# Exact three-part bf16 messages in the scatter of a Gaussian graph layer

**Trace summary.** How to read it: one execution, slowest core, us unless ns; L and a number is a source line. 1 busy time by engine, 2 the same in 40 slices (tenths; PEclk the granted TensorE clock), 3 DMA queues, 4 the chain that set the end, 5 groups by cost and what they waited for, 6 DMA issues and landing times. The chain is left out here.

```text
span 8901.1 us, 93531 instructions
## 1 busy us (share of the span) xinstructions
PE 4994.5 (56%) x31067; PEld 3560.9 (40%) x31067; DVE 3984.7 (45%) x6900; ACT 1693.4 (19%) x2813; POOL 4470.9 (50%) x4320
## 2 busy tenths in 40 slices
PE   4444448399711111014999986689999144444443
PEld 4444436255411111003777763345555133333332
DVE  6555557344312222113666642167776244444433
ACT  1111101155400000002555540000000022211211
POOL 3777740200277777651000002377777377777774
PEclk9999996556555555556999998899999577777766
DMA  4222200122233333792111116711111111111175
GB/s 76 76 70 76 76 25 22 37 96 96 90 77 80 77 80 77 59 55 51 46 42 41 41 57 248 280 40 36 37 37 34 18 17 18 18 17 17 17 15 14
DMA packets 564706, 531.87 MB, mean 60 GB/s; under 512 B 405867, under 2 KB 482060, under 8 KB 559513
## 3 DMA queue, kind: packets, MB, share of 16 engines
q0 software_dynamic: 137696, 130.26, 14.3%
q1 hardware_dynamic: 365604, 377.15, 13.8%
q10 hardware_dynamic: 61344, 23.69, 1.1%
HBM read 410.17 MB, written 120.99 MB: 60 GB/s over the span
## 5 line engine op out<-in xcount | busy, mean ns | idle before, releaser
L922 POOL DMA_INDIRECT at_far<-att_table,at_rec x1184 | 1149.3, 971 | 1110.5 <-DMA at_rec<-rec_r 751.1
L1448 POOL DMA_INDIRECT p_far<-table,p_rec x1184 | 1337.5, 1130 | 405.5 <-issue 360.3
L1349 PE MATMUL p_ps_outer<-p_spread,p_basis 64*125 64x256 f32 (+2 forms) x9472 | 1328.9, 367 | 179.7 <-DVE p_spread L1297 175.8
L1349 PEld LDWEIGHTS p_ps_outer<-p_spread,p_basis 64*125 64x125 f32 (+2 forms) x9472 | 1130.2, 184 | 384.7 <-issue 215.0
L1401 ACT COPY p_outer<-p_ps_outer 125x512 f32<-125x512 f32 x1776 | 929.4, 718 | 985.0 <-PE p_ps_outer L1349 979.6
L2005 PE MATMUL g_l_ps_sum<-g_l_row,g_l_of 128*128 128x400 f32 x3224 | 1084.7, 500 | 19.1 <-DVE g_l_of L1959 19.1
L523 POOL DMA_INDIRECT rec_r<-so_r_rec,so_r_place x806 | 835.1, 1036 | 245.5 <-issue 245.5
L1935 POOL DMA_INDIRECT g_l_got<-table,g_l_index x806 | 834.2, 1035 | 245.7 <-issue 245.7
L1359 PE MATMUL p_ps_out<-p_outer,p_w 125*64 125x256 f32 (+2 forms) x7474 | 786.9, 388 | 98.1 <-ACT p_outer L1401 57.9
L2005 PEld LDWEIGHTS g_l_ps_sum<-g_l_row,g_l_of 128*128 128x128 f32 x3224 | 613.3, 190 | 491.1 <-DVE g_l_of L1959 20.3
L1766 POOL DMA_INDIRECT g_l_rows<-table,chunk_node x74 | 70.7, 955 | 1262.0 <-issue 1262.0
(11 more groups left out here) (437 smaller groups left out, 6105.2 us busy)
## 6 DMA issues: line engine op xcount, KB each, us to landing
adjacent<-ad_by_chunk SPq DMA_DIRECT2D x74, 800.0 KB, 3.3
g_l_counts<-adjacent SPq DMA_DIRECT2D x74, 800.0 KB, 6.7
g_l1d_counts<-adjacent SPq DMA_DIRECT2D x74, 800.0 KB, 6.7
so_r_row<-pad_src SPq DMA_DIRECT2D x62, 832.0 KB, 6.2
far<-at_far SPq DMA_DIRECT2D x37, 1024.0 KB
p_far<-far SPq DMA_DIRECT2D x37, 1024.0 KB, 4.9
so_r_low<-pad_lo_src SPq DMA_DIRECT2D x62, 416.0 KB, 4.7
at_far<-att_table,at_rec POOLq DMA_INDIRECT x1184
```

Source lines behind the costliest of these rows:

```text
L922: pool.indirect_dma_start(out=far[b][:, t, :], out_offset=None, in_=g.att_table[:, :], in_offset=bass.IndirectOffsetOnAxis(ap=rec[b][:, t, ...
L1349: last = self.nc.tensor.matmul(to.rearrange("k f c -> k (f c)"), basis[part, t % self.HT, :], rows[part, t % self.XT, :, :].rearrange("p f ...
L1448: pool.indirect_dma_start(out=sl.far[b][:, t, :], out_offset=None, in_=table[:, :], in_offset=bass.IndirectOffsetOnAxis(ap=sl.rec[b][:, t, ...
```

**Starting point.**

| | us |
|---|---|
| median of 3 runs | 8909.63 (8908.48 to 8914.97) |
| the profiled execution | 8903.0 |
| its span | 8901.1 |
| PE busy in the span | 4994.5 (56%) |
| DVE busy | 3984.7 (45%) |
| POOL busy | 4470.9 (50%) |
| ACT busy | 1693.4 (19%) |
| the changed stage, first to last product | 1084.2 (5822.6 to 6906.8) |

**Computes.**

```python
diff = edge_vectors[:, None, :] - mu[None, :, :]
gauss = jnp.exp(-0.5 * jnp.sum(diff * diff / (EPS + sigma[None] ** 2), axis=-1))   # [E, 3]
xj = x[src] @ g                                                                   # [E, 96]
msg = jnp.sum(xj.reshape(e, k, cout) * gauss[:, :, None], axis=1)                 # [E, 32]
summed = jax.ops.segment_sum(msg, dst, num_segments=n)
count = jax.ops.segment_sum(jnp.ones((e,), x.dtype), dst, num_segments=n)
out = summed / jnp.maximum(count, 1.0)[:, None]
return out + x @ root + bias
```

**Change tried.** The mixed messages are split into three bf16 parts: a cast, what is left of the message, a cast of that, and so on. Placing them is now four multiplications, one for each place, over all three parts. One-hots, placed messages and the zeros that open and close the sums are in bf16. Each tile has six products in bf16 in place of two in fp32. TensorE's first product now waits for the first messages and no longer for the iota.

```diff
         iota_i, iota = sb("iota_i", [P, WIDE], I32), sb("iota", [P, WIDE])
-        zero = sb("zero", [P, P])
...
         mixed = sb("mixed", [P, HB, F])
-        of4 = [sb(f"of4{b}", [P, HB, 4, F]) for b in two]
-        row1 = [sb(f"row1{b}", [P, HB, WIDE]) for b in two]
+        parts = sb("parts", [P, HB, 3, F], BF16)
+        of4 = [sb(f"of4{b}", [P, HB, 3, 4, F], BF16) for b in two]
+        row1 = [sb(f"row1{b}", [P, HB, WIDE], BF16) for b in two]
...
                     ch.step(nc.vector.tensor_add(mixed[:], mixed[:], rows3[:, :, 2, :]))
-                    b4 = [P, HB, 4, F]
-                    nc.vector.tensor_mul(of4[b][:], mixed[:].unsqueeze(2).to_broadcast(b4),
-                                         g.edge_of4[:, cols, :].unsqueeze(3).to_broadcast(b4)).then_inc(ready, 1)
+
+                    ch.step(nc.vector.tensor_copy(parts[:, :, 0, :], mixed[:]))
+                    ch.step(nc.vector.tensor_sub(mixed[:], mixed[:], parts[:, :, 0, :]))
+                    ch.step(nc.vector.tensor_copy(parts[:, :, 1, :], mixed[:]))
+                    ch.step(nc.vector.tensor_sub(mixed[:], mixed[:], parts[:, :, 1, :]))
+                    ch.step(nc.vector.tensor_copy(parts[:, :, 2, :], mixed[:]))
+                    b4 = [P, HB, 3, F]
+                    for k in range(4):
+                        last = nc.vector.tensor_mul(of4[b][:, :, :, k, :], parts[:],
+                                                    g.edge_of4[:, cols, k].unsqueeze(2).unsqueeze(3).to_broadcast(b4))
+                    last.then_inc(ready, 1)
...
-                pe.wait_ge(mixes, 1)
+                pe.wait_ge(ready, 1)
                 for k in two:
-                    nc.tensor.matmul(ps_sum[k][:], zero[:], iota[:, 0:COLS], start=True, stop=False)
+                    nc.tensor.matmul(ps_sum[k][:], g.zero_bf[:], row1[0][:, 0, 0:COLS], start=True, stop=False)
...
                         for j in range(HB):
-                            for k in two:
-                                last = nc.tensor.matmul(ps_sum[k][:], of4[b][:, j, :, :].rearrange("p k f -> p (k f)"),
-                                                        row1[b][:, j, k * COLS:(k + 1) * COLS], start=False, stop=False)
+                            for part in range(3):
+                                for k in two:
+                                    last = nc.tensor.matmul(ps_sum[k][:], of4[b][:, j, part, :, :].rearrange("p k f -> p (k f)"),
+                                                            row1[b][:, j, k * COLS:(k + 1) * COLS], start=False, stop=False)
```

More of the change, by code:

```diff
@@ L1921, in stage_messages @@
         gathered = [rows_sem(nc, f"{name}_gathered{b}") for b in two]
-        iotas, steps, indexed, mixes, ready, summed, all_in, copied, turned, out, stored, taken = (
-            sem(n) for n in ("iotas", "steps", "indexed", "mixes", "ready", "summed", "all_in", "copied", "turned", "out", "stored", "taken"))
+        iotas, steps, indexed, ready, summed, all_in, copied, turned, out, stored, taken = (
+            sem(n) for n in ("iotas", "steps", "indexed", "ready", "summed", "all_in", "copied", "turned", "out", "stored", "taken"))
         with nc.Block() as block:
@@ L1957, in mix @@
                     ch.step(nc.vector.tensor_add(mixed[:], mixed[:], rows3[:, :, 2, :]))
-                    b4 = [P, HB, 4, F]
-                    nc.vector.tensor_mul(of4[b][:], mixed[:].unsqueeze(2).to_broadcast(b4),
-                                         g.edge_of4[:, cols, :].unsqueeze(3).to_broadcast(b4)).then_inc(ready, 1)
+                    ch.step(nc.vector.tensor_copy(parts[:, :, 0, :], mixed[:]))
[8 more added lines that the diff above has]
+                    last.then_inc(ready, 1)
                 for b in two:
                     index_of(b, b)
-                ch.put(nc.vector.memset(zero[:], 0.0))
                 dve.wait_ge(iotas, 1)
                 ch.step(nc.vector.tensor_copy(iota[:], iota_i[:]))
-                dve.sem_inc(mixes, 1)
                 for b in two:
@@ L2003, in _ @@
                         for j in range(HB):
-                            for k in two:
-                                last = nc.tensor.matmul(ps_sum[k][:], of4[b][:, j, :, :].rearrange("p k f -> p (k f)"),
-                                                        row1[b][:, j, k * COLS:(k + 1) * COLS], start=False, stop=False)
+                            for part in range(3):
+                                for k in two:
+                                    last = nc.tensor.matmul(ps_sum[k][:], of4[b][:, j, part, :, :].rearrange("p k f -> p (k f)"),
+                                                            row1[b][:, j, k * COLS:(k + 1) * COLS], start=False, stop=False)
                         last.then_inc(summed, 1)
                 for k in two:
-                    nc.tensor.matmul(ps_sum[k][:], zero[:], iota[:, 0:COLS], start=False, stop=True).then_inc(all_in, 1)
+                    nc.tensor.matmul(ps_sum[k][:], g.zero_bf[:], row1[0][:, 0, 0:COLS], start=False, stop=True).then_inc(all_in, 1)
                 pe.wait_ge(copied, 2)
```

**Effect.** The edit cost 1.3% of the run time.

| | before | changed |
|---|---|---|
| median, us | 8909.25 (8895.37 to 8919.02, 6 runs) | 9022.9 (9019.93 to 9025.57, 6 runs) |
| span of the profiled execution, us | 8901.1 | 9017.3 |
| PE busy, us | 4994.5 | 4861.0 |
| DVE busy, us | 3984.7 | 4374.3 |
| POOL busy, us | 4470.9 | 4516.5 |

The ratio is 1.0127, with a 95% interval of 1.0114 to 1.0140: the change makes the kernel 1.3% slower. From the first copy of the indices to the last product the stage took 1108 us before (5798.6 to 6906.8) and 1223.5 us after (5801.9 to 7025.4). These 115 us are the difference but for 1 us: the spans of the two profiled executions differ by 116 us, the medians by 114.

What follows compares the result with a forecast made beforehand. VectorE was to become the limit at 19.2 us a step; 61 steps of 1.7 us more (105 us), first messages 6 us later and last products 4 us sooner gave about 107 us more: 9016 us, range 8980 to 9060.

Steps and rivals of the forecast that it cites:

- TensorE stops being the limit: In the changed stage, 78 bf16 products a step take 13.1 to at most 16.5 us, against 17.49 us before.
- GpSimd stays beneath VectorE: In the changed stage, GpSimd's 13 gathers take 17.2 us a step, beneath VectorE's 19.2 us.
- the case in which the gathers bind: If VectorE needs only some 16.2 us a step, the gathers' 17.2 us bind: kernel about 8890 us.
- The placing: VectorE's product with the masks goes from 1.81 us to four of 1248 elements, 4 x 1.38 = 5.5 us a step.
- The split: Making the bf16 parts on VectorE adds three casts (0.41 us each) and two subtractions (0.62 each): 2.5 us a step.
- The one-hots: VectorE's one-hots stay at 8.10 us a step, since they still read fp32.
- the weighting, the adds and the index copy: On VectorE, weighting and two adds stay at 2.84 us a step; the index copy is counted with gaps, without its own size.
- The sum: 61 steps of 1.7 us more are 105 us; first messages 6 us later, last products 4 us sooner: about 107 us more.
- The other side: Bf16 operands let mask multiplies and subtractions run two elements a cycle; VectorE some 16.2 us, kernel about 8890; no separate chance.

**Why the prediction was right, and where a term was off.**

The main cause is VectorE's added work. Splitting each message into three bf16 parts and placing all three takes it from 12.9 us of work in a 17.5 us step to 19.3 us. It thereby becomes the limit of the 62 steps in TensorE's place. With two of three casts, both subtractions and two thirds of the placing left out, and all bf16 products kept, the kernel took 8890.01 us, on a chip where the kernel before took 8930.92 and the changed one would take 9044 (by the ratio 1.0127).

- **That TensorE stops being the limit** held. Its 78 products of a step were foreseen between 13.1 and 16.5 us. In the trace they took from 13.4 to 16.3 us, against VectorE's 19.34 for a step. With a third of its products left out the kernel took 9043.83 us, the same as the 9044 of the changed kernel.
- **That GpSimd stays beneath VectorE** held. With one gather of 13 left out the kernel took 9044.38 us, again the same. Once most of VectorE's added work was also gone the same gather was worth 0.95% of the kernel before. Its size was off. I took its 13 gathers as 17.2 us a step, from 817.8 us of work and 240.4 us of issue for 789 gathers, but this sum comes to 17.4 us, right beneath TensorE's 17.49. In the changed kernel they need about 18.1 us (1094 ns each and 0.30 us to the next), so the room beneath VectorE was 1.2 us and not 2. Where they really bound, with one part placed, the step was 16.8 us. The kernel time of about 8890 us that I named for the case in which the gathers bind rests on the 17.2 us; with 17.4 us it would be about 8906 us.
- **The placing** was foreseen at 4 x 1.38 = 5.5 us and took 5.5 us (5.56 with its tail, overlapping the next instruction). The rate of the fp32 multiply just ahead of it, 1.04 ns an element, was the right one to use. 1248 x 1.04 ns are 1.30 us; the further 0.08 us of each product, which the forecast used without saying so, are what the placing of the kernel before took from its start to the next instruction (1.81 us) beyond its 1664 x 1.04 ns.
- **The split was mis-sized.** I foresaw 2.5 us a step, with three casts at 0.41 us, from a cast of another layer that moved 640 elements in 495 ns. It took 3.2 us, since each cast took 586 ns for 416 elements. That's as long as the subtraction of 416 elements beside it (592 ns), which goes at 1.04 ns an element, and not twice as fast. The step that failed is taking a rate from a row with the same types and not looking at the shape. The other cast writes 20 rows of 32 elements, this one 13 rows of 32 beside a source of 416 in one piece. With the parts laid in contiguous blocks the same cast took 376 ns, and the kernel 9008.46 us in place of 9044. By the Trainium skill, VectorE: DVE Perf Modes, Mode 2×_2P, a one-source operation within SBUF moves two elements a cycle when the outermost dimension is even, or odd and equal in source and destination. Here it's 13 against 416, and the trace agrees (586 ns, and 376 ns with 416 on both sides). Contiguous blocks change the gaps between the rows along with their number; that the other cast was fast with 20 separate rows speaks for the number, but no run changed it alone.
- **The one-hots** were foreseen at 8.10 us and took 7.9 us, now written in bf16. This took back 0.2 us of the split's 0.7, and the weighting, the adds and the index copy another 0.3. That the step came out at 19.34 us against 19.2 is in part luck: errors that I hadn't seen cancelled.
- **The sum.** 61 steps of 1.85 us more are 113 us. The first placed messages come 6.6 us later (the stage's first index copy to the first product: 30.6 us against 24.0) and the last step's products end 4.1 us sooner (13.4 us against 17.5). That's 115 us, which is what the stage took more. I foresaw 107, and 9016 us against the 9022.9 measured, within the 8980 to 9060 that I gave.
- **The other side**, in which bf16 operands would let the placing and the subtractions run at two elements a cycle, didn't come about. The subtractions, which have an fp32 input and write fp32, took 592 ns in the changed kernel, as the fp32 adds of the same size do. The placing kept its time for a reason I hadn't given. With the masks in bf16 as well, so that all operands of the placing were 16 bits wide, each still took 1452 ns and the kernel 9021.55 us. The Trainium skill, VectorE: DVE Perf Modes, What auto-detection actually checks, asks for a step of one in every tensor besides 16 bits. The mask is repeated over its 32 neighbours, and this run agrees.

**What to carry to other kernels.**

A cheaper form of a product is paid for where its operands are made. Ahead of such a change, add up the idle time of the engine that would do it: here VectorE had 4.6 us a step and was given 6.4. Look for the next limit too; GpSimd's gathers stood at 17.4 us a step beneath TensorE's 17.49, and even with most of VectorE's added work left out the kernel gained only 0.44%. When a rate is taken from another row, its access pattern has to match as well as its types: the layout of what the casts write was worth 36 us here.

**What the runs showed that I had not expected.**

TensorE's clock falls in the pauses that VectorE now causes. Before, it worked without a pause and the granted clock of the stage was 0.99 to 1.00. The changed kernel's stage, by stretches (window, length, busy time of each engine, granted clock, DMA share, GB/s), is at 0.88:

```profile
5832.00:7026.00 1194.00, 950.42 (x4840) 507.05 (x4840) 1157.49 (x1586) 0.08 (x1) 859.39 (x784) 0.88 0.15 32
```

The timeline of the changed kernel shows where it is lost:

```profile
6335.99 16.05 PE L2012 MATMUL g_l_ps_sum<-g_l_row,g_l_of 128*128 128x400 bf16 x78 [4.31 <-DVE g_l_of L1966]
6336.30 0.15 PEld L2012 LDWEIGHTS g_l_ps_sum<-g_l_row,g_l_of 128*128 128x128 bf16 x1 [0.18 <-issue]
6336.64 0.15 PEld L2012 LDWEIGHTS g_l_ps_sum<-g_l_row,g_l_of 128*128 128x128 bf16 x1 [0.18 <-issue]
```

After a wait of 4.31 us the first weight loads follow each other at 0.334 us, which is 400 columns at 1.2 GHz, and the 78 products take 16.05 us; the last step's took 13.37 us after 3.64 us of waiting. The Trainium skill, TensorE: Matmul & The Clock Gate, HAM oscillation, tells of such a half clock at the start of each burst that follows a wait for DMA, and the trace agrees in this step, where the wait was for VectorE. It doesn't agree in the last one, whose 13.37 us are the least that any step's products took. The length of the wait alone doesn't say how much is lost: after 3.38 us of waiting the products of the step ahead of the last took 14.79 us. It cost no time here, since VectorE's step was longer still: with a third of the products left out the stage's clock fell further, to 0.76, and the kernel took the same.

Some of GpSimd's gathers take longer beside the two-input operations of VectorE, in the timeline of the changed kernel:

```profile
6330.74 1.90 POOL L1935 DMA_INDIRECT g_l_got<-table,g_l_index  x1 [0.30 <-issue]
...
6341.98 0.95 POOL L1935 DMA_INDIRECT g_l_got<-table,g_l_index  x1 [0.30 <-issue]
```

The gather that met the start of the placing (6330.37 to 6335.93) took 1.90 us, the two behind it in the same placing 1.06 each, the one beside the one-hots 0.95. On average a gather took 1094 ns with the whole change, 1037 ns in the kernel before and 990 ns with one part placed. The sum of VectorE's two-input work doesn't explain this order: it was 4.5 us a step before and 4.7 with one part placed. The longest single instruction of the placing may: 1892 ns before, where the gather beside it took 1.73 us, and 585 ns with one part placed, where none in two steps took more than 1.20. By the Trainium skill, SBUF — State Buffer, Who interferes with whom, a VectorE instruction with two SBUF inputs contends with a GpSimd instruction that reads SBUF. The longer gathers beside the placing agree, but no run here isolates it, and the gathers beside the placing differ among themselves.
